# Experts in 17 token units instead of 18: tiles of 4, 4 and then 6, 2, 1, with weight blocks copied for the small tiles, and five residual buffers

### Which function is being tuned?

```python
x = x + _L0_attn_ref(_layernorm(x, axis=-1), Wq, Wf, Wi, Wo, g_weight)   # x: (8, 2048, 2048)
x = x + _L0_ffn_ref(_layernorm(x, axis=-1), gate_w, w_gate, w_up, w_down)

# _L0_attn_ref, 16 heads of 128 x 128
q = silu(x @ Wq);  g = log_sigmoid(x @ Wf);  k = 1 - exp(g);  v = x @ Wi
h = h * exp(g_t)[..., None] + outer(k_t, v_t);  o_t = q_t @ h            # over time
return rms_norm(o, g_weight) @ Wo

# _L0_ffn_ref, 2 experts, FF = 8192
probs = softmax(x @ gate_w.T);  sel = argmax(probs);  top_w = probs[sel]
g = x @ w_gate[e].T;  u = x @ w_up[e].T;  h = silu(g) * u;  y = h @ w_down[e].T
out = y[sel] * top_w
```

### Which lines change?

The tiles become 4, 4, 6, 2 and 1 units, 17 in all; the groups are 4+4 and 6+2+1. Each group still gathers two streams of weight blocks. In the first group one stream belongs to each tile. In the second, slot 0 holds the block of the six-unit tile's expert and slot 1 the block of the other expert. The tiles of two and of one unit can belong to either expert, so ScalarE copies the right one of the two blocks for the two-unit tile, and VectorE does so for the one-unit tile, at an offset read from a register; TensorE reads the copies. In gate and up, the one-unit tile holds its tokens stationary and streams gate and up weights together, 256 columns; the product has tokens on the partitions and is turned back by eight transposes for each chunk. In the output projection there are five residual buffers instead of three, the later three banks of PSUM change places with the first three, the waits for the residual and for the rank come later, the token's weight is formed one tile later, the `bn_stats` are interleaved with the residual adds, and the 22 small multiplications of the table become one.

The core of the diff:

```diff
-TILES = (7, 2, 5, 4)
-GROUPS = ((2, 3), (0, 1))
+TILES = (4, 4, 6, 2, 1)
+GROUPS = ((0, 1), (2, 3, 4))
+NSTR = 4
+NSEL = 2
...
+                    xt34 = [wa.enter_context(nc.sbuf_tensor(f"xt{i + 3}", [128, 1536], F32)) for i in range(2)]
...
-            pw = [pp[0], pp[1], pp[2], sp, op, hp]
+            pw = [sp, op, hp, pp[0], pp[1], pp[2]]
...
-                    sy.dma_start(out=xt[i % 3][:], in_=x_tm[i * 128:(i + 1) * 128, 512:2048]
-                                 ).then_inc(s_xt[i % 3], 16)
+                    sy.dma_start(out=xt[i % NXT][:], in_=x_tm[i * 128:(i + 1) * 128, 512:2048]
+                                 ).then_inc(s_xt[i % NXT], 16)
...
+                sy.wait_ge(s_pj, n_front + CH)
+                load_x(3)
+                load_x(4)
...
+                    if i >= 1 and i - 1 + NXT < CH:
+                        sy.wait_ge(s_nd, i)
+                        sy.wait_ge(s_xst[(i - 1) % NXT], 32 * ((i - 1) // NXT + 1))
+                        load_x(i - 1 + NXT)
...
+                def weight_of(i):
+                    v.wait_ge(s_ex, i + 1)
+                    v.tensor_scalar(exc[:, i:i + 1], exc[:, i:i + 1], 1.0, None, ALU.add)
+                    v.drain()
+                    v.reciprocal(tokw[:, 2 * i + 1:2 * i + 2], exc[:, i:i + 1])
...
-                    v.drain()
-                    for db in range(3):
+                        v.drain()
...
                     if i >= 1:
+                        weight_of(i - 1)
                         rank_to_row(i - 1)
-                    v.wait_ge(s_ex, i + 1)
-                    v.tensor_scalar(exc[:, c], exc[:, c], 1.0, None, ALU.add)
-                    v.drain()
-                    v.reciprocal(tokw[:, 2 * i + 1:2 * i + 2], exc[:, c])
-                    v.drain()
...
-                for c in range(NU + len(TILES)):
-                    v.tensor_tensor(ct3[:, c, :], ct3[:, c, :], oneh[:], ALU.mult)
+                v.tensor_tensor(ct3, ct3, oneh[:].unsqueeze(1).broadcast_to([128, NCOL, NU]), ALU.mult)
...
-                        if gd == 0:
+                        if gd == 3:
...
-                        if db == 2 and i >= 1:
-                            rank(i - 1)
+                    if i >= 1:
+                        rank(i - 1)
...
+            h1 = Ep(nc.sbuf_tensor("h1", [128, FC * 128], BF16))
+            cpw = [Ep(nc.sbuf_tensor(f"cpw{i}", [128, 2 * H], BF16)) for i in range(2)]
...
                 def gather_weights(n):
-                    gi, ch, kind, tl, blkno = stream[n]
+                    gi, r = divmod(n, 2 * NP)
+                    p, i = divmod(r, 2)
                     if n >= NSLOT:
-                        k2, c2 = freed[n - NSLOT]
-                        g.wait_ge(s_mu if k2 == 0 else s_my, c2)
+                        gf, rf = divmod(n - NSLOT, 2 * NP)
+                        pf = rf // 2
+                        if gf == 0:
+                            wait_used(gf, pf, i)
+                        else:
+                            if i == 0:
+                                wait_used(gf, pf, first_tile[gf])
+                            g.wait_ge(s_cp[0], pf + 1)
+                            g.wait_ge(s_cp[1], pf + 1)
                     g.indirect_dma_start(
-                        out=wsl[n % NSLOT][:], out_offset=None, in_=wall.rearrange("e b p c -> (e b p) c"),
-                        in_offset=bass.IndirectOffsetOnAxis(ap=idxw[:, tl:tl + 1], axis=0),
-                        element_offset=blkno * 128 * 2 * H).then_inc(s_ws[n % NSLOT], 16)
+                        out=w_slot(n % NSLOT), out_offset=None,
+                        in_=wall.rearrange("e b p c -> (e b p) c"),
+                        in_offset=bass.IndirectOffsetOnAxis(ap=idxw[:, 2 * gi + i:2 * gi + i + 1], axis=0),
+                        element_offset=block_of(p) * 128 * 2 * H).then_inc(s_ws[n % NSLOT], 16)
...
+                def copy_for_two(p):
+                    s0 = slot_of(1, p, 0)
+                    s_.wait_ge(s_ws[s0], 16 * loads_of(1, p, 0))
+                    s_.wait_ge(s_ws[s0 + 1], 16 * loads_of(1, p, 1))
+                    if p >= 1:
+                        k, c = used[(1, p - 1, GROUPS[1][1])]
+                        s_.wait_ge(s_mu if k == 0 else s_my, c)
+                    s_.copy(cpw[0][:], wsl[:, bass.ds(sel + s0 * 2 * H, 2 * H)]).then_inc(s_cp[0], 1)
...
+                            if gi == 1 and b == FC:
+                                s_.wait_ge(s_ht, ch + 1)
+                                s_.copy(hb[:].rearrange("p (f t) -> p f t", f=FC)[:, :, (usl - 1) * 128:usl * 128],
+                                        tpv[0].rearrange("p (f t) -> p f t", f=FC)).then_inc(s_hc, 1)
+                            if gi == 1 and p + 1 < NP:
+                                copy_for_two(p + 1)
...
+                def copy_for_one(p):
+                    s0 = slot_of(1, p, 0)
+                    v.wait_ge(s_ws[s0], 16 * loads_of(1, p, 0))
+                    v.wait_ge(s_ws[s0 + 1], 16 * loads_of(1, p, 1))
+                    if p >= 1:
+                        k, c = used[(1, p - 1, GROUPS[1][2])]
+                        v.wait_ge(s_mu if k == 0 else s_my, c)
+                    v.tensor_copy(cpw[1][:], wsl[:, bass.ds(sel + s0 * 2 * H, 2 * H)]).then_inc(s_cp[1], 1)
...
+                                    if w > 1:
+                                        dst, up = hb[:, c0:c0 + w * 128], pu[n % 2][:, 0:w * 128]
+                                    else:
+                                        dst, up = h1[:, f * 128:(f + 1) * 128], pu[n % 2][:, 128:256]
+                                        if f == 0 and ch >= 1:
+                                            v.wait_ge(s_ht, ch)
+                                    v.tensor_tensor(dst, tmp4[n % 2][:, 0:w * 128], up,
+                                                    ALU.mult).then_inc(s_hm, 1)
...
+                def weights(gi, p, tl):
+
+                    i = GROUPS[gi].index(tl)
+                    if gi == 0 or i == 0:
+                        t.wait_ge(s_ws[slot_of(gi, p, i)], 16 * loads_of(gi, p, i))
+                        return w_slot(slot_of(gi, p, i))
+                    t.wait_ge(s_cp[i - 1], p + 1)
+                    return cpw[i - 1][:]
...
+                            if w == 1:
+                                w2 = wt.rearrange("p (g k c) -> p g k c", g=2, k=NK)
+                                t.wait_ge(s_hm, n - 1)
+                                for k in range(NK):
+                                    mm = t.matmul(pu[n % 2][:, 0:256], xv[:, k, ts], w2[:, :, k, :],
+                                                  start=(k == 0), stop=(k == NK - 1))
+                                mm.then_inc(s_mu, 1)
+                                n += 1
+                                continue
...
+                            if gi == 1 and loc == 0:
+                                for f in range(FC):
+                                    mm = t.transpose(tpv[0][:, f * 128:(f + 1) * 128],
+                                                     h1[:, f * 128:(f + 1) * 128], identb[:])
+                                mm.then_inc(s_ht, 1)
+                            if gi == 1 and loc == 1:
+                                t.wait_ge(s_hc, ch + 1)
...
+        tab[p0, NU:NCOL] = [of[0], of[1], of[2], 1 - of[2], of[3] != of[2], of[4] != of[2]]
```

More of the change, by code:

```diff
@@ L34 @@
 PD = CAP - 2048
+NXT = 5
 def _preload_set(nc, eng, set_name):
@@ L157, in build_program @@
         s_wm = sem("s_wm")
-        s_xt = [sem("s_xt0"), sem("s_xt1"), sem("s_xt2")]
+        s_xt = [sem(f"s_xt{i}") for i in range(NXT)]
         s_bn = sem("s_bn")
@@ L168, in build_program @@
         s_tab = sem("s_tab")
-        s_xst = [sem("s_xst0"), sem("s_xst1"), sem("s_xst2")]
+        s_xst = [sem(f"s_xst{i}") for i in range(NXT)]
         s_xlst = [sem("s_xlst0"), sem("s_xlst1")]
@@ L410, in _ @@
                     x1v = x1_d[512 * i:512 * (i + 1), :].rearrange("(p c) d -> p c d", c=4)
[L411 to L419, removed]
+                    sy.dma_start(out=x1v[:, 0, :], in_=x1a(i)).then_inc(s_xst[i % NXT], 16)
+                    sy.dma_start(out=x1v[:, 1:4, :], in_=xt[i % NXT][:].rearrange("p (c d) -> p c d", c=3)
+                                 ).then_inc(s_xst[i % NXT], 16)
+                    if i >= 1 and i - 1 + NXT < CH:
+                        sy.wait_ge(s_nd, i)
+                        sy.wait_ge(s_xst[(i - 1) % NXT], 32 * ((i - 1) // NXT + 1))
+                        load_x(i - 1 + NXT)
+                for j in range(NXT):
+                    sy.wait_ge(s_xst[j], 32 * len(range(j, CH, NXT)))
                 for j in range(2):
@@ L1027, in build_program @@
         s_sc = [sem(f"s_sc{j}") for j in range(usl)]
+        s_cp = [sem("s_cp0"), sem("s_cp1")]
+        s_ht = sem("s_ht")
+        s_hc = sem("s_hc")
         ulead = [sum(len(gunits[j]) for j in range(gi)) for gi in range(len(GROUPS) + 1)]
+        NPB = FC + 4
+        NP = NCH * NPB
```

(124 more changed lines are left out.)

88 lines of the change are left out of this document (43 added, 45 removed).

### Where does the old version spend its time?

How to read it: one execution, slowest core, us unless ns; L and a number is a source line. 1 busy time by engine, 2 the same in 40 slices (tenths; PEclk the granted TensorE clock), 3 DMA queues, 4 the chain that set the end, 5 groups by cost and what they waited for, 6 DMA issues and landing times.

```text
span 4505.2 us, 61026 instructions; the slowest of 8 cores (4459.2 to 4505.2 us)
## 1 busy us (share of the span) xinstructions
PE 4106.6 (91%) x24224; PEld 2281.6 (51%) x24224; DVE 1341.3 (30%) x2667; ACT 762.6 (17%) x1278; POOL 532.5 (12%) x599
## 2 busy tenths in 40 slices
PE   6799999988639999999999998588999999999997
PEld 3555555533225555555555554244555555555553
DVE  5555555565411221212212121112121221212212
ACT  4355555532110000000000000000000000000000
POOL 1000000000031111111111111041111111111113
PEclk9899999999859999999999999798999999999999
DMA  7212121166759977777777776379777777777775
GB/s 125 33 34 39 29 34 29 25 145 131 148 111 211 165 136 137 134 135 137 135 137 132 138 134 127 77 161 210 137 138 136 132 135 138 137 134 133 138 137 145
DMA packets 90036, 543.51 MB, mean 121 GB/s; under 512 B 12112, under 2 KB 12496, under 8 KB 36064
## 3 DMA queue, kind: packets, MB, share of 16 engines
q0 software_dynamic: 77040, 493.10, 59.8%
q1 hardware_dynamic: 12720, 46.51, 4.7%
HBM read 941.35 MB, written 47.24 MB: 219 GB/s over the span
## 4 chain that ended last, share of the span: by engine, by line
PE 66%; DMA 4%; issue 1%; POOL 0%; another core or an unknown queue 0%; ACT 0%; DVE 0%; POOLq 0%; DVEq 0%; ACTq 0%; SPq 0%
PE pg L1294 22%; PE py L1319 22%; PE pu L1301 22%; DMA xg<-xln_d,idxt 2%; DMA yac<-x_d,idxt 1%; DMA wsl<-wall,idxw 1%; PE pg L1273 1%; POOL wsl L1119 0%; POOL tabu L1098 0%; ACT xs L1205 0%; DVE yac L1259 0%; POOL out_s L1139 0%; POOLq L1108 0%; POOLq L1118 0%
## 5 line engine op out<-in xcount | busy, mean ns | idle before, releaser
L1294 PE MATMUL pg<-xs,wsl 128*128 128x256 bf16 (+2 forms) x6144 | 1066.8, 327 | 8.7 <-issue 4.6
L1301 PE MATMUL pu<-xs,wsl 128*128 128x256 bf16 (+2 forms) x6144 | 1062.1, 326 | 1.7 <-issue 1.7
L1319 PE MATMUL py<-wsl,hb 128*128 128x512 bf16 x4608 | 1017.8, 384 | 25.8 <-DVE yac L1259 20.3
L1294 PEld LDWEIGHTS pg<-xs,wsl 128*128 128x128 bf16 x6144 | 602.6, 98 | 412.1 <-issue 16.6
L1301 PEld LDWEIGHTS pu<-xs,wsl 128*128 128x128 bf16 x6144 | 600.8, 98 | 400.3 <-issue 3.1
L1249 DVE TENSOR_TENSOR hb<-tmp,pu 128x384 bf16<-128x384 bf16 (+2 forms) x384 | 213.0, 555 | 1805.0 <-PE pu L1301 1772.5
L1319 PEld LDWEIGHTS py<-wsl,hb 128*128 128x128 bf16 x4608 | 455.0, 99 | 581.6 <-issue 52.5
L1119 POOL DMA_INDIRECT wsl<-wall,idxw x384 | 360.1, 938 | 2648.9 <-PE pu L1301 1645.8
L1216 ACT ACTIVATE tmp<-pg 128x384 bf16<-128x384 f32 (+2 forms) x384 | 188.1, 490 | 2711.1 <-PE pg L1294 2669.9
L1259 DVE SCALAR_TENSOR_TENSOR yac<-py,tabu,yac 128x512 f32<-128x512 f32 x576 | 432.1, 751 | 701.1 <-PE py L1319 653.5
L839 PE MATMUL pp<-xb,wq 128*128 128x512 bf16 x1024 | 237.8, 385 | 12.9 <-DVE xb L592 12.9
(11 more groups left out here) (140 smaller groups left out, 1935.6 us busy)
## 6 DMA issues: line engine op xcount, KB each, us to landing
xt<-x_tm SPq DMA_DIRECT2D x16, 768.0 KB, 6.6
x_d<-xt SPq DMA_DIRECT2D x16, 768.0 KB, 12.8
xb<-x_fm POOLq DMA_DIRECT2D x16, 512.0 KB, 48.0
wq<-wqh POOLq DMA_DIRECT2D x16, 512.0 KB, 5.1
wi<-wip POOLq DMA_DIRECT2D x8, 1024.0 KB, 8.0
wf<-wfh POOLq DMA_DIRECT2D x16, 512.0 KB, 6.0
xln_d<-xlt SPq DMA_DIRECT2D x16, 512.0 KB, 10.1
xb<-wod POOLq DMA_DIRECT2D x6, 1024.0 KB, 25.7
```

Of the source, the lines that this page charges most:

```text
L1294: mm = t.matmul(pg[n % 2][:, 0:w * 128], wt[:, k * 128:(k + 1) * 128], xs[:, c0:c0 + w * 128], start=(k == 0), stop=(k == NK - 1))
L1301: mm = t.matmul(pu[n % 2][:, 0:w * 128], wt[:, H + k * 128:H + (k + 1) * 128], xs[:, c0:c0 + w * 128], start=(k == 0), stop=(k == NK - 1))
L1319: mm = t.matmul(py[y % 4][:], hb[:, h0:h0 + 128], wt[:, c * 512:(c + 1) * 512], start=(c == 0), stop=(c == FC - 1))
```

### What were the times without the change?

| | before |
|---|---|
| median of 3 runs | 4499.65 us (4495.47 to 4504.68) |
| the profiled execution's own time | 4506.74 us |
| its span, slowest core | 4505.2 us (the cores: 4459.2 to 4505.2) |
| mean granted TensorE clock, by core | 0.962 to 0.968 |
| TensorE busy | 4106.6 us, 91% |
| VectorE, ScalarE, GpSimd busy | 1341.3, 762.6, 532.5 us |
| gate, up and down matmuls of the experts, busy | 1066.8, 1062.1, 1017.8 us |
| TensorE idle for gathered token rows | 151.7 us |
| weight blocks gathered | 384 |

### Did it help?

Faster: a run takes 4.7% less time than it did.

| | before | after |
|---|---|---|
| median | 4499.09 us (4495.47 to 4504.68) | 4295.73 us (4278.72 to 4366.31) |
| ratio | | 0.9533, 95% interval 0.9507 to 0.9558 |
| the profiled execution's own time | 4506.74 us | 4299.36 us |
| its span, slowest core | 4505.2 us (core 4) | 4297.8 us (core 3) |
| TensorE busy | 4106.6 us | 3939.4 us |

The kernel became 4.7% faster, about 203 us; 4,338 us had been predicted.

What follows compares the result with a forecast made beforehand. TensorE was taken to bound the expert part. Experts -159 us, exposed copies +10, gap between groups +7 and output projection -20 sum to -162 us: 4,338 us, range 4,275 to 4,400.

Steps and rivals of the forecast that it cites:

- all before the first gate matmul: Output projection, before the experts: five residual buffers and the later ranking return some 20 us of TensorE's idle time.
- first group of the experts: Gate and up 1.80 us less in each of 64 blocks, 115 us; 256 down matmuls saved, 55 us; forecast -170 us.
- gap between the groups: Between the two expert groups: may grow by 7 us, since row gathers hide behind shorter steps.
- second group, with copies and transposes: Second expert group: 3 us of longer steps, 8 us of transposes, some 10 us of exposed copies; forecast +21 us.
- The experts without copies and gap: Both expert groups, from measured step durations, with the transposes: -159 us.
- So it fits: Weight traffic: still 384 blocks, 12% less time in the first group; DMA at 0.78 share, 140 GB/s, has reached 224.
- The copies of weight blocks for the two small tiles: Second group: ScalarE's copies an estimated 4.4 us, mostly hidden behind TensorE; exposed 0 to 0.3 us, some 10 us in all.
- The transposes of the one-unit tile: Second group: 64 transposes at 0.118 us each add 8 us.
- The output projection: TensorE idle some 45 us, partly while three residual buffers wait for store and load; five buffers and later ranking return some 20.
- The rival, 4,750 us through exposed copies: Second group: copies do not hide, 4.4 us exposed in each of 96 blocks, giving back 422 us; slower had chance 0.04.

### Why was the prediction right in direction and main mechanism, and 42 us too high?

The main cause of the 203 us is one token unit fewer, 17 instead of 18. TensorE bounds the experts. Two 4-unit steps in place of a 3-, a 2- and a 4-unit step save 1.80 us a block, and each chunk has one down unit less. With this alone, in the old kernel with tiles of 7, 2, 4 and 4 units, the dies' mean span fell from 4483 to 4298 us (from 4477 on the same chip). The second cause is the residual ring of the output projection: five buffers instead of three. With three put back the changed kernel lost 29 of its 216 us on the same measure.

The forecast had four parts. On the mean of the eight cores they came out as follows.

| part | forecast, us | measured, us |
|---|---|---|
| all before the first gate matmul | -20 | -57 |
| first group of the experts | -170 | -157 |
| gap between the groups | +7 | in the line above; nothing seen |
| second group, with copies and transposes | +21 | -0.8 |

Point by point:

- The experts without copies and gap, -159 us from the durations of the steps. The sum came out, at -157.8 us, but partly by luck: the first group gained 13 us less than forecast and the second cost 12 us less. In the first group TensorE's busy time fell by 167 us, close to the 170 forecast, and its idle time rose by 10. The chains of the slowest cores show where. The stretch up to the last chunk's down blocks became 152.0 us shorter, where the forecast has 163: the 115 for gate and up, and seven eighths of the 55 for down. Most of the missing 11 us is TensorE's wait for weight blocks: 12.8 us in the changed kernel, 2.6 before. "So it fits", said of the weight traffic, was right in the steady part (DMA share 0.87, TensorE busy 1050 of 1050 us) but not at the start, where the gathers of the accumulators run beside the weights (1.02 share, 208 GB/s).
- The gap between the groups, +7 us. This step failed: nothing of it came. The down blocks with the gathers between them went from 178.5 to 172.1 us, about the 6.9 us of one unit fewer in four down blocks; TensorE's wait for rows there is 88.4 us before and 89.6 after. The forecast took the row gathers as running behind the down steps. The chain shows that they follow them: GpSimd first waits for a weight slot that the down block itself frees, then issues the row gather, and TensorE waits for it whole. So the length of the down steps does not matter to it. Core 3 after (start us, us, what):

```profile
2602.03 7.08 PE py L1445 x32
...
2609.87 0.94 POOL wsl L1179
2610.81 0.27 issue
2611.08 9.02 DMA xg<-xln_d,idxt
2620.10 0.24 issue
2620.34 1.87 PE pg L1386 x16
```

- The copies of weight blocks for the two small tiles, exposed by 10 us. This term was wrong: with the copies left out the second group took 1530.2 us, with them 1529.6. ScalarE's took 3.61 us, not 4.4, VectorE's 1.23 us. The Trainium skill, "ScalarE: Activation LUTs", section "What ACT_TABLE_LOAD costs", gives 186 ns + 0.833 ns an element for an instruction with immediate scale and bias, an estimated 3.60 us for 4,096; this trace agrees with 3.607. The Trainium skill, "VectorE: DVE Perf Modes", section "Side-by-side: where the cycles go for N=2048 bf16", gives four bf16 elements a cycle and a fixed part of about 158 cycles for such a copy, an estimated 1.23 us; the trace has 1.226.
- The transposes of the one-unit tile, +8 us. Eight of them take 0.45 us in the chain, so 64 take 3.6 us. The forecast took their price from row transposes of the stage before, 1.88 us for 16 after a wait for DMA, which is more per piece. Together with the copies and 3 us of longer steps, the second group was forecast at +21 us and came out at -0.8 on the mean of the cores. TensorE's work there did grow, by 6.8 us, as the 3 us of steps and 3.6 of transposes say; its idle time fell by 7.5 us, from 26.4 to 18.9, which the forecast did not have and no run explains. The slowest core shows it too, first before, then after:

```profile
2955.76:4492.12 1536.36, 1508.78 (x8448) 828.30 (x8448) 321.50 (x479) 94.08 (x192) 241.86 (x257) 0.99 0.78 144
```

```profile
2750.32:4284.74 1534.42, 1515.18 (x9536) 932.91 (x9536) 440.02 (x638) 448.35 (x360) 244.09 (x254) 0.99 0.78 144
```

- The output projection, -20 us. This is the term that was mis-sized most. The idle time of TensorE there was read rightly, some 45 us (42.1 on the mean of the cores), and its cause too: with three buffers VectorE waits 49 to 73 us for the residual's load, with five this wait is gone. But 32 us of the idle time came back and not 20; 9.9 us remained. A further 9 us came from the matmuls themselves: of the 768 here, 50 a core took over 500 ns before, where 379 is usual, and 16 a core in the changed kernel. Between 1100 and 1200 us the granted clock was 0.86 on the slowest core before and 0.91 after. So the stretch shortened by 42 us (222.0 to 180.3), and the new front alone on the old experts took 50 us off the dies' mean span. In the changed kernel the front is worth less: three buffers put back cost 23 us of this stretch, and the whole old front 28 (29 and 31 us of the dies' mean span). The remaining 14 of the 42 us appeared together with the 17 units, and their cause stays open. The other 15 us before the first gate matmul are an earlier start of the stretch (7 us) and a shorter way from its end to the first gate (8 us). The forecast counted the idle time as only partly the ring's. The rank's wait for `posi`, 42.6 to 59.8 us before, looked like a cause of its own; with the old order and five buffers it was 8.4 to 15.3 us, so it was mostly the ring's late residual seen from TensorE.
- The rival, 4,750 us through exposed copies, did not come about: with and without the copies the dies average 4267.8 and 4269.2 us.

What stays open. The two parts do not add up: the new front took 50 us off the old experts (54 on the same chip), but only 31 us off the new ones, though chips differ by up to 11 us. With the whole old front, the changed kernel's output projection took 208 us, while the kernel of 17 units in the old code took 222 with the same order of work and three buffers; why was not tried. Each is one profiled execution, and the latter's dies average 4310.6 us where that kernel's six dies average 4298.1, so part of the 14 us can be scatter. Five of the six profiles of kernels with 17 units, all but that with the old order and five buffers, start that stretch 5 to 10 us earlier on the mean than those with 18; the smaller clearing of spare rows would be a reason, untested. The changed kernel's DMA is full in the output projection (share 0.99); whether it is the next limit there was not tried. What the joined one-unit step saves was not run either.

### What carries over to other kernels?

On an engine that is busy without a gap, price a change of tiling by the measured duration of each step shape; here TensorE's busy time moved within 3 us of that price in the first group and 5 us in the second. Then look at the idle time by itself, since a change in it (10 us more in one group, 7 less in the other) is not in that price. Work moved to engines with slack costs nothing as long as its result is needed later than it takes: 192 copies, 464 us of engine time, moved the end by nothing that could be measured. When a wait stands behind another engine's result, follow it back before giving it a share of its own: a starved ring shows up as idle time on every engine behind it, and here TensorE's idle time in the stretch was 10 us with five buffers and 28 with three put back.

### What did the runs show of the hardware that was not expected?

VectorE's copy from SBUF to SBUF of 4,096 bf16 elements took 1.23 us, ScalarE's 3.61 us. Some of GpSimd's issues of indirect transfers grew while VectorE copied. The tile `yac` of core 3, with the copies (duration ns min/median/max):

```profile
L1200 POOL DMA_INDIRECT out_s<-yac,idx x68: 954/960/2014, 2737.9 to 4286.4; - x68
```

and without them:

```profile
L1197 POOL DMA_INDIRECT out_s<-yac,idx x68: 954/960/997, 2697.3 to 4233.8; - x68
```

The longest went from 997 to 2014 ns, the median stayed. Each core of the changed kernel has seven or eight indirect issues of 1.06 us or more, and every one of them overlaps a VectorE copy. The Trainium skill, "SBUF — State Buffer", section "SBUF: two separate sides", says that VectorE in a two-port mode and GpSimd take a shared port pair in turns, the later one blocked for the whole instruction. The trace fits with it: these issues are longer by about one copy or less, and no indirect issue is longer than 1.03 us on any core of the kernel without the copies. It cost no time that could be measured; that the six slots loaded ahead are the reason was not tried.
